# Linear-recurrence attention and routed experts on eight cores: all step products of TensorE in one loop, experts behind them, clamps on GpSimd

## The edit

All 56 unit products now stand in one loop on TensorE, 28 steps of two halves; a step is one level of 128 tokens, and the two halves are its two groups of 8 runs. The right factors of four steps are held in four slots of `turned`, and the left factors, once kept in `gates`, in four slots of `left_factors`; SyncE copies each step's left factors to `path` by DMA, from which the states inside the runs are filled in later. TensorE does all logits first (128 tokens in five groups, the last 256 tokens in nine pairs), then the loop, then all projections, routers and experts. The work on the gates is done for 64, 64, 128, 128 and 128 tokens, not eight times for 64. VectorE turns one or two levels of 16 runs at a time. The clamp of the experts' up part moves from VectorE to GpSimd; the choice of the first states moves from three GpSimd instructions to one on ScalarE and one on VectorE. Expert weights are loaded in pieces between the copies. All engines' orders change accordingly.

```diff
@@ -43,38 +43,46 @@
 WIDE = 2 * M1
 QUADS = P // PAD
 
-TURNS = ((1, 4), (4, 8))
-NT = len(TURNS)
-NPAD = 2
+BLOCKS = [(0, 1), (1, 2), (2, 4), (4, 6), (6, 8)]
+BLOCK_OF = {h: b for b, (lo, hi) in enumerate(BLOCKS) for h in range(lo, hi)}
+
+
+SLOTS = 4
+STEPS = NCH * LEVELS
+HALVES = 2
+CRUNS = HALVES * RUNS
+
+PADS = ((1, 4), (4, 8))
+TURNS = []
+while sum(hi - lo for lo, hi in TURNS) < STEPS:
+    first = TURNS[-1][1] if TURNS else 0
+    alone = first % SLOTS == SLOTS - 1 or first % LEVELS == LEVELS - 1
+    TURNS.append((first, first + (1 if alone else 2)))
 NB = 3
 
 
-UNITS = [
-    (0, 1), (0, 2), (1, 1), (0, 3), (1, 2), (0, 4), (1, 3), (0, 5), (1, 4), (2, 1), (0, 6), (1, 5),
-    (0, 7), (2, 2), (1, 6), (3, 1), (2, 3), (1, 7), (2, 4), (3, 2), (2, 5), (3, 3), (4, 1), (2, 6),
-    (3, 4), (2, 7), (4, 2), (3, 5), (4, 3), (3, 6), (5, 1), (4, 4), (3, 7), (5, 2), (4, 5), (5, 3),
-    (4, 6), (5, 4), (4, 7), (5, 5), (6, 1), (6, 2), (5, 6), (6, 3), (5, 7), (6, 4), (6, 5), (7, 1),
-    (6, 6), (7, 2), (6, 7), (7, 3), (7, 4), (7, 5), (7, 6), (7, 7),
+
+RING = [
...
-    ("expert", 3, 1), ("expert", 3, 2), ("expert", 3, 3), ("expert", 3, 4), ("expert", 3, 5),
-    ("expert", 3, 6), ("expert", 3, 7),
+RING_BANKS = [
+    5, 6, 5, 6, 5, 6, 5, 4, 6, 5, 4, 6, 5, 4, 6, 5, 4, 6, 5, 4, 6, 5, 4, 6,
+    5, 4, 6, 5, 4, 6, 5, 4, 6, 5, 4, 6, 5, 4, 6, 5, 4, 6, 5, 4, 6, 5,
 ]
 RING_AT = {job: k for k, job in enumerate(RING)}
-RING_BANKS = (5, 6, 4)
...
@@ -153,13 +161,15 @@
         z = sb("z", [P, T])
         rz = sb("rz", [P, T])
 
-        pad = sb("pad", [P, NPAD, RUNS, LEVELS, PAD])
-        turned = sb("turned", [P, NPART, RUNS, LEVELS, PAD])
+        pad = sb("pad", [P, 2, LEVELS, CRUNS, PAD])
+        turned = sb("turned", [P, SLOTS, CRUNS, PAD])
+        left = sb("left_factors", [P, SLOTS, HALVES, RUNS, M1])
+        path = sb("path", [P, NCH, LEVELS, CRUNS, M1])
         whole = sb("whole", [P, NPART * RUNS, 2, M1])
         states = sb("states", [P, NPART * RUNS + 1, 2, M1])
         picked = sb("picked", [P, 2, RUNS, M1])
         chosen = sb("chosen", [P, 2, RUNS, M1])
-        terms = sb("terms", [P, RUNS, LEVELS, M1])
+        terms = sb("terms", [P, LEVELS, RUNS, M1])
         prod = sb("prod", [P, WIDE])
         yt = sb("yt", [P, T])
 
...
@@ -263,9 +285,25 @@
             sp.dma_start(wo[:, :], wo_d).then_inc(in_wo, 16)
             sp.dma_start(rw[:, :], rw_d).then_inc(in_router, 16)
             sp.dma_start(rb[:, :], rb_d.partition_broadcast(P)).then_inc(in_router, 16)
-            sp.dma_start(gu[:, :, :], gu_d).then_inc(in_gu, 16)
-            sp.dma_start(dn[:, :, :, :], dn_d).then_inc(in_dn, 16)
+            def keep_path(first, end):
+
+                for k in range(first, end):
+                    sp.wait_ge(step_ps, HALVES * (k + 1))
+                    sp.dma_start(path[:, k // LEVELS, k % LEVELS, :, :], left[:, k % SLOTS, :, :, :].rearrange("p x c k -> p (x c) k")
+                                 ).then_inc(path_ok[k % SLOTS], 16)
+
+            def load_experts(lo, hi):
+                sp.dma_start(gu[:, lo:hi, :], gu_d[:, lo:hi, :]).then_inc(in_gu, 16)
+
+            keep_path(0, 4)
+            for e in range(E):
+                load_experts(e, e + 1)
+                keep_path(4 + e, 5 + e)
+            for e in range(0, E, 2):
+                sp.dma_start(dn[:, e:e + 2, :, :], dn_d[:, e:e + 2, :, :]).then_inc(in_dn, 16)
+                keep_path(12 + e // 2, 13 + e // 2)
             sp.dma_start(db[:, :], db_d).then_inc(in_dn, 16)
+            keep_path(16, STEPS)
 
             def store(m):
                 sp.wait_ge(res_ok, m + 1)
...
-            def add_inputs(h, l):
-                pool.wait_ge(step_ok, UNIT_AT[h, l] + 1)
-                pool.wait_ge(u_ok, 2 * (h + 1))
-                g, u = gates_of(h), runs_of(u_sb, h)
-                nc.gpsimd.tensor_tensor(g[:, :, l, 0], g[:, :, l, 0], u[:, :, l], ALU.add).then_inc(step_u_ok, 1)
-
-            def choose(h):
-
-                pool.wait_ge(scan, 2 * (RUNS * (h + 1) - 1))
-                if h >= 1:
-                    pool.wait_ge(chosen_ok, h)
-                if h >= 2:
-                    pool.wait_ge(terms_ok, h - 1)
-                at = slice(h * RUNS, (h + 1) * RUNS)
-                nc.gpsimd.tensor_scalar(picked[:, 0, :, :], states[:, at, 0, :], even, None, ALU.mult).then_inc(picked_ok, 1)
-                nc.gpsimd.tensor_scalar(picked[:, 1, :, :], states[:, at, 1, :], odd, None, ALU.mult).then_inc(picked_ok, 1)
-                pool.wait_ge(picked_ok, 2 * (h + 1))
-                nc.gpsimd.tensor_tensor(chosen[:, h % 2, :, :], picked[:, 0, :, :], picked[:, 1, :, :], ALU.add
-                                        ).then_inc(chosen_ok, 1)
+            def add_inputs(k, half):
+
+                g, l = k // LEVELS, k % LEVELS + 1
+                h = HALVES * g + half
+                pool.wait_ge(step_ok, HALVES * k + half + 1)
+                pool.wait_ge(u_ok, 2 * (BLOCK_OF[h] + 1))
+                slot = left[:, (k + 1) % SLOTS, half, :, 0]
+                nc.gpsimd.tensor_tensor(slot, slot, runs_of(u_sb, h)[:, :, l], ALU.add).then_inc(left_ok[half], 1)
 
             def second_rstd(m):
...
+            def clamp_up(m, e):
+                k = m * E + e
+                pool.wait_ge(up_ok, k + 1)
+                nc.gpsimd.tensor_scalar(up[:, k % NB, :], up[:, k % NB, :], 1.0 + LIMIT, 1.0 - LIMIT, ALU.min, ALU.max
+                                        ).then_inc(clamp_ok, 1)
 
...
+            def logits_out(kind, q):
+
+                job = (kind, q)
+                act.wait_ge(logit_ps, LOGIT_AT[job] + 1)
+                if kind == "group":
+                    lo, hi = LOG_GROUPS[q]
+                    tokens, n, v_of = slice(P, 2 * P), P, v_ok[1]
+                else:
...
-            def pads(h, part):
-
-                act.wait_ge(norm_ok, h + 1)
-                if h >= NPAD:
-                    act.wait_ge(turned_ok, NT * (h - NPAD) + part + 1)
-                lo, hi = TURNS[part]
-                source = gates_of(h)[:, :, lo:hi, 1:M1]
-                nc.scalar.activation(pad[:, h % NPAD, :, lo - 1:hi - 1, 0:M], source, ACT.Copy, scale=even).then_inc(pad_ok, 1)
-                nc.scalar.activation(pad[:, h % NPAD, :, lo - 1:hi - 1, M:PAD], source, ACT.Copy, scale=odd).then_inc(pad_ok, 1)
-
-            def steps_out(first, end):
-                for k in range(first, end):
-                    h, l = UNITS[k]
-                    act.wait_ge(step_ps, k + 1)
-                    if l < LEVELS:
-                        nc.scalar.activation(gates_of(h)[:, :, l, :], step_bank(k), ACT.Copy).then_inc(step_ok, 1)
-                    else:
-                        at = slice(h * RUNS, (h + 1) * RUNS)
-                        nc.scalar.activation(whole[:, at, 0, :], step_bank(k), ACT.Copy, scale=even)
-                        nc.scalar.activation(whole[:, at, 1, :], step_bank(k), ACT.Copy, scale=odd).then_inc(step_ok, 1)
+                    nc.scalar.activation(v_sb[:, tokens], source[:, :, M1 - lo], ACT.Copy).then_inc(v_of, 1)
+
+            def gate_exp(b):
+                act.wait_ge(sub_ok, b + 1)
+                nc.scalar.activation(gates[:, block(b), :], gates[:, block(b), :], ACT.Exp).then_inc(exp_ok, 1)
+
+            def pads(g, part):
+
+                act.wait_ge(norm_ok, BLOCK_OF[HALVES * g + 1] + 1)
+                lo, hi = PADS[part]
+                if g >= 2:
+                    act.wait_ge(step_ps, HALVES * (LEVELS * (g - 2) + hi - 1))
+                source = chunk_of(g)[:, lo:hi, :, 1:M1]
+                nc.scalar.activation(pad[:, g % 2, lo - 1:hi - 1, :, 0:M], source, ACT.Copy, scale=even).then_inc(pad_ok, 1)
+                nc.scalar.activation(pad[:, g % 2, lo - 1:hi - 1, :, M:PAD], source, ACT.Copy, scale=odd).then_inc(pad_ok, 1)
+
+            def begin(g, half):
+
+                h, k = HALVES * g + half, LEVELS * g
+                act.wait_ge(u_ok, 2 * (BLOCK_OF[h] + 1))
+                if k >= SLOTS:
+                    act.wait_ge(path_ok[k % SLOTS], 16 * (k // SLOTS))
+                nc.scalar.activation(left[:, k % SLOTS, half, :, :], gates_of(h)[:, :, 0, :], ACT.Copy).then_inc(left_ok[half], 1)
+
+            def step_out(k, half):
+                g, l = k // LEVELS, k % LEVELS + 1
+                act.wait_ge(step_ps, HALVES * k + half + 1)
+                if l < LEVELS:
+                    if k + 1 >= SLOTS:
+                        act.wait_ge(path_ok[(k + 1) % SLOTS], 16 * ((k + 1) // SLOTS))
+                    nc.scalar.activation(left[:, (k + 1) % SLOTS, half, :, :], step_bank(half), ACT.Copy).then_inc(step_ok, 1)
+                else:
+                    first = (HALVES * g + half) * RUNS
+                    nc.scalar.activation(whole[:, first:first + RUNS, 0, :], step_bank(half), ACT.Copy, scale=even)
+                    nc.scalar.activation(whole[:, first:first + RUNS, 1, :], step_bank(half), ACT.Copy, scale=odd
```

(358 more changed lines are left out.)

713 lines of the change are left out of this document (324 added, 389 removed).

## The program it belongs to

```python
# attention part, one sequence, after LayerNorm, modulation and RMSNorm (h: T x D)
v = (h @ W_v.T).reshape(B, T, H, M)                      # H = 8 heads, M = 16
gate_logits = (h @ W_a.T).reshape(B, T, H, M, M + 1)
gates = jax.nn.softmax(gate_logits, axis=-1)
a0, A = gates[..., 0], gates[..., 1:]                    # A: a 16 x 16 matrix per head and token
def step(state, inp):
    At, ut = inp
    new = jnp.einsum('bhij,bhj->bhi', At, state) + ut    # ut = a0 * v
    return (new, new)
_, ys = jax.lax.scan(step, init, (A_t, u_t))             # 512 dependent steps
x = x + ga * (h0 + h_out @ W_out.T)                      # h_out is ys, h0 the attention's input
# second part: LayerNorm, modulation, then 8 experts, the best 4 weighted by a softmax
gate = jnp.minimum(gate, 7.0); up = jnp.clip(up, -7.0, 7.0)
act = (up + 1.0) * gate * jax.nn.sigmoid(1.702 * gate)
out = jnp.einsum('nei,edi->ned', act, down_proj) + down_proj_bias
x = x + gb * jnp.einsum('ned,ne->nd', out, combine)
```

## The kernel as it stood

| | |
|---|---|
| Time, median (lowest to highest) | 191.01 us (190.98 to 194.1) |
| The profiled execution | 191.1 us; span of its slowest core 189.2 us, of all cores 184.5 to 189.2 us |
| TensorE: matmuls, weight loads | 141.1 us (75%), 129.6 us (69%) |
| VectorE | 147.0 us (78%) |
| ScalarE | 99.0 us (52%) |
| GpSimd | 52.5 us (28%) |
| Mean granted clock of TensorE, by core | 0.769 to 0.789 |

### Its profile

One profiled execution on the slowest core, in us unless ns is written; L12 is line 12 of the kernel. 1 busy time (PEld: TensorE's weight loads), 2 busy tenths in 40 slices (PEclk: granted clock), 3 DMA queues, 4 the chain that ended last, 5 costly groups with the idle time before them and its releaser, 6 DMA issues. The chain is left out here.

```text
span 189.2 us, 9555 instructions; the slowest of 8 cores (184.5 to 189.2 us)
## 1 busy us (share of the span) xinstructions
PE 141.1 (75%) x4164; PEld 129.6 (69%) x4164; DVE 147.0 (78%) x457; ACT 99.0 (52%) x285; POOL 52.5 (28%) x115
## 2 busy tenths in 40 slices
PE   0279409957957678448576989859998899989992
PEld 0168409957946567337566978759988889889891
DVE  1344589999999987439447999889899868998674
ACT  3150648976854813111123779518655537665880
POOL 2122002124114143406401581234642213413000
PEclk9999975995555555555558558975999969999999
DMA  3999400000000000000000000000000000000000
GB/s 66 237 316 298 171 0 3 7 3 3 7 3 5 3 7 3 3 3 3 7 3 5 7 0 3 3 7 5 3 5 3 17 3 0 2 17 0 16 0 17
DMA packets 2937, 6.01 MB, mean 32 GB/s; under 512 B 968, under 2 KB 2128, under 8 KB 2640
## 3 DMA queue, kind: packets, MB, share of 16 engines
q1 hardware_dynamic: 2464, 5.34, 9.4%
q10 hardware_dynamic: 432, 0.07, 0.2%
HBM read 5.14 MB, written 0.26 MB: 29 GB/s over the span
## 5 line engine op out<-in xcount | busy, mean ns | idle before, releaser
L1225 PE MATMUL ps<-gates,turned 32*32 32x17 f32 x3584 | 50.6, 199 | 23.8 <-issue 23.3
L1225 PEld LDWEIGHTS ps<-gates,turned 32*32 32x32 f32 x3584 | 46.0, 132 | 29.8 <-issue 27.2
L1271 PE MATMUL ps<-h2t,gu_sb 128*128 128x128 f32 x256 | 38.8, 307 | 0.0
L1271 PEld LDWEIGHTS ps<-h2t,gu_sb 128*128 128x128 f32 x256 | 35.8, 219 | 0.4
L312 POOL TENSOR_TENSOR gates<-gates,u_sb 128x8 f32<-128x8 f32 x48 | 13.7, 290 | 59.4 <-ACT gates L449 59.4
L480 ACT ACTIVATE up<-ps,bgu 128x128 f32<-128x128 f32 x64 | 20.1, 370 | 15.9 <-PE ps L1271 15.2
L1199 PE MATMUL ps<-hnt,wl_sb 128*128 128x128 f32 x108 | 21.3, 366 | 8.4 <-issue 7.0
L449 ACT ACTIVATE gates<-ps 128x136 f32<-128x136 f32 x48 | 13.5, 286 | 25.7 <-PE ps L1225 25.3
L1199 PEld LDWEIGHTS ps<-hnt,wl_sb 128*128 128x128 f32 x108 | 19.1, 268 | 8.9 <-issue 7.3
L718 DVE CUSTOM_DVE_ANT_0 prod<-whole,states,u_sb 128x34 f32<-128x34 f32 x64 | 16.2, 253 | 10.1 <-ACT whole L453 9.0
L1283 PE MATMUL ps<-dn_sb,hid 128*128 128x128 f32 x128 | 21.3, 300 | 3.3 <-DVE yacc L826 1.8
(11 more groups left out here) (101 smaller groups left out, 185.8 us busy)
## 6 DMA issues: line engine op xcount, KB each, us to landing
gu_sb<-gu SPq DMA_DIRECT2D x1, 2048.0 KB, 12.8
wl_sb<-wl SPq DMA_DIRECT2D x3, 384.0 KB, 7.6
dn_sb<-dn SPq DMA_DIRECT2D x1, 1024.0 KB
sg<-wmod SPq DMA_DIRECT2D x1, 256.0 KB, 8.8
out<-res SPq DMA_DIRECT2D x4, 64.0 KB, 1.6
x_sb<-x SPq DMA_DIRECT2D x1, 192.0 KB, 4.8
sg<-wmod SPq DMA_DIRECT2D x1, 128.0 KB, 3.8
cst_sb<-cst ACTq DMA_DIRECT2D x1, 65.0 KB, 4.0
```

The lines of the kernel that those rows point to most:

```text
L1225: last = nc.tensor.matmul(step_bank(k)[rows, c, :], turned[rows, h, c, l - 1, :], left_of[rows, c, l - 1, :], start=True, stop=True)
L1271: last = nc.tensor.matmul(bank[:, q * P:(q + 1) * P], gu[:, e, q * P:(q + 1) * P], h2t[:, m % 2, :], start=True, stop=True)
```

## Forecast, written ahead of the run

VectorE's 147.0 us busy time was the nearest bound, falling to some 140 us. Loop ending near 100 us, experts from about 108 us for 61 to 64 us, plus waits and 2 us to device time, gave 176 us, range 165 to 191.

## Timing with the edit

The edit saved 4.7% of the run time.

The changed kernel takes 181.64 us (median; 181.24 to 182.6 us) against 191.0 us (190.04 to 194.1 us): a ratio of 0.9533 with a 95% interval of 0.9475 to 0.9591, 4.7% faster. The forecast was 176 us with a range of 165 to 191 us.

The account below looks back on a forecast made before the run.

Parts of the forecast that it names:

- The rate of products: TensorE's product loop: 381 small matmuls read as 12 units in 10 us, so 56 units need 47 us.
- VectorE sets the pace of the loop: Product loop: 28 steps need about 57 us of VectorE against 47 us of TensorE, so the loop ends near 100 us.
- The first product at 40 us: Start of the loop: more VectorE gate work stands ahead, postponing the first product from 32 to 40 us.
- The experts' stretch of 61 to 64 us: After the loop, from about 108 us: TensorE 51 us, VectorE about 54 us; at 85% packing it ends at 170 to 172 us.
- some allowance for waits: End of the sum: some waits between steps and 2 us from span to device time lead to 176 us.
- The clamps: Experts' up part: 9.1 us leaves VectorE, about 2 us of choices returns, some 140 us stay; a GpSimd clamp may take 1.2 us.
- The strongest rival: Loop on TensorE: strict order and jumps back cost some us in each of 7 passes; 195 us; slower by over 2%: 0.13.

## Looking back

### Why the direction was right and the reasons mostly were not

The main cause: the gain comes from the loop, because in straight code TensorE was short of instructions. With the loop written out, the same products in the same order took 106.9 us instead of 72.6 us and the kernel 216.0 us instead of 181.6 us; written out with half as many instructions for the same columns (each second run multiplied by its neighbour's right factor) it took 182.7 us, in the one run made. In the kernel before and in the written-out form TensorE stopped again and again after 250 or so instructions of products (127 recorded matmuls and 127 weight loads), mostly for 1.5 to 2.1 us, also in the middle of a product unit (64 recorded matmuls), where it waits for no semaphore.

The instruction queue moved 0.54 and 0.52 MB there and 0.13 MB with the loop, where the pauses were gone after the first pass. Writing the loop out added 6144 instructions and 24 packets to that queue: 256 instructions a packet. The Trainium skill, in "Runtime: NRT & Kernel Launch", section "Instruction fetch mechanics", has TensorE's instruction memory refilled in blocks of 256 instructions. The size of the bursts agrees. The same section of the Trainium skill calls the cost of passing a block mostly hidden; here it was not, and the measurement decides. The copies by DMA that the change adds are not what slows the supply: in the kernel before, which has none of them, with the DMA engines 4% busy between 76 and 84 us, bursts started at 77.31 and 81.26 us, 3.95 us apart. Whether a block comes faster when fewer than eight cores fetch was not tried.

That the forecast's direction came out right is in part luck. Its gain was to come from less work on VectorE and a packed order; nothing in it counted the instructions that the loop spares, without which the change would have made the kernel 25 us slower.

Step by step:

- The rate of products. The forecast read 381 recorded matmuls in 10 us as 12 units (a unit is one level of the matrix products for 8 runs) and so gave 56 units 47 us. A unit is 64 recorded matmuls (3584 for 56), so the rows meant 6 units in 10 us and 94 us in all. This step was wrong by a factor of two. It hid both that the old rate was poor and why: with 0.93 us for an undisturbed unit, 56 units need 52 us, and at that rate the rest of the 94 us was pauses, waits and other work of TensorE.
- VectorE sets the pace of the loop, 57 us. Wrong. The loop took 72.6 us and ended at 112.5 us, not near 100 us. With two row maxima of 2.4 us each taken from VectorE's queue the products ran just as long and the kernel took 182.0 us. VectorE's load as such was judged well: it was busy 60.9 us between 40 and 112 us. TensorE needs 52 us of the 72.6 us at the lower clock; the other 20 us are waits, of which the trace puts 19.1 us down to semaphores in front of the products (turn, copy and addition) and to the jumps back of the loop, which come to 1.5 us. Part is additions on GpSimd that VectorE's long instructions hold up: with VectorE's subtractions and normalisations in four pieces the products' stretch was 70.2 us, though the kernel's 180.8 us is not clear of 181.6 us. The rest was not taken apart.
- The first product at 40 us. Right: 39.9 us.
- The experts' stretch of 61 to 64 us, started at 108 us. The length was right: from 118.1 us to the span's end of 180.8 us are 62.7 us. Only the start was late, by 10 us, as the loop ended late. The point forecast of 176 us was 5.6 us low, less than that, since it had some allowance for waits.
- The clamps: 9.1 us taken off VectorE, which left some 140 us of work on it. Right as a direction, too large as a share: VectorE was busy 143.3 us, and 147.1 us with the clamps put back on it in the changed kernel, which cost 3.0 us (184.65 us). Why 9.0 us of clamps add only 3.8 us of busy time was not taken apart. Moved to GpSimd in the kernel before and nothing else changed, they made it 196.1 us, 5 us slower. On GpSimd a clamp took 0.49 us, not the 1.2 us that was estimated from an operation on another shape.
- The strongest rival held that the jump back stops TensorE in each of the 7 passes. It had the sign of the loop wrong. After the first pass, 512 recorded matmuls, the next burst began after a gap of 0.25 us, at 53.61 us. Counted by 512 matmuls a pass, all six jumps back have such a gap, of 0.22 to 0.28 us and 1.5 us in sum, where the rival's price was some us for each. The section of the Trainium skill named above warns that a taken branch to code outside the current window stalls; no stall of more than these 0.28 us shows here.

The new order alone is no gain. With it and straight code the kernel is 25 us slower than the old one. The likely reason is that TensorE then has nothing but products to do while instructions run short, whereas the old order had logits, projections and experts in between, with far fewer instructions for their time; the old order with a loop was not tried. What the order does give is a clean tail: TensorE's clock is full from about 125 us on, where before it was 0.73 of full between 100 and 130 us, and the matmuls of the experts' gate and up parts took 34.6 us instead of 38.8 us (34.5 us with the loop written out, so this is the order's part). The stretch of the kernel before, and this group before and after:

```profile
100.00:130.00 30.00, 24.71 (x903) 22.45 (x902) 27.65 (x90) 17.48 (x52) 12.71 (x23) 0.73 0.02 4
```
```profile
L1271 PE MATMUL ps<-h2t,gu_sb 128*128 128x128 f32 x256 | 38.8, 307 | 0.0
```
```profile
L1375 PE MATMUL ps<-h2t,gu_sb 128*128 128x128 f32 x256 | 34.6, 291 | 0.0
```

### What to carry to other kernels

Count instructions, not only work: where an engine idles for nothing at regular counts (here mostly 1.5 to 2.1 us after every 127 or so recorded small matmuls and their weight loads), suspect its instruction stream; here a loop, or wider instructions, gave 33 to 34 us back, while moving the clamps to another engine gave 3 us. Check how many records one unit of work leaves before turning a count into a rate. A change that is made of several parts can hold one that is worth 34 us, others that cost 25 us without it, and one worth 3 us, and only taking them apart tells which.

### What the runs showed of the hardware that was not expected

- Straight code of small matmuls on TensorE was supplied at about 254 instructions in 3.8 us; in a loop with 1024 matmuls and weight loads in its body, 384 matmuls and as many loads passed in 5.57 us without a pause, and going round came with a gap of 0.22 to 0.28 us. The instruction queue carried 0.13 MB with the loop and 0.52 MB without, so the body was not fetched again for each of the 7 passes.
- An elementwise operation of VectorE with both inputs in SBUF blocks a GpSimd addition outright: 2.29 us instead of 0.21 us, to the end of VectorE's 2.36 us instruction. The Trainium skill, in "SBUF — State Buffer", section "Who interferes with whom", has this as a port pair that one of the two holds for a whole instruction. The trace agrees. Larger blocks on VectorE thus lengthen the waits of small operations on GpSimd, a mean of 0.403 us against 0.313 us with 32-token pieces. Taking away two of VectorE's reductions of the same 2.4 us, which read one input, left the mean at 0.404 us.
- TensorE's granted clock stayed at its lower level, 0.50 of full (1.2 of 2.4 GHz), through all 72 us of 32x32 products, though the engine was busy 53.8 us of them and ran the last long burst, 448 recorded matmuls, for 6.55 us without a gap.
